# Second half of each head attended behind its scores, ahead of the projection units and the transposes

**Profile.** How to read it: one execution, slowest core, us unless ns; L and a number is a source line. 1 busy time by engine, 2 the same in 40 slices (tenths; PEclk the granted TensorE clock), 3 DMA queues, 4 the chain that set the end, 5 groups by cost and what they waited for, 6 DMA issues and landing times. The chain is left out here.

```text
span 825.1 us, 13373 instructions
## 1 busy us (share of the span) xinstructions
PE 816.6 (99%) x4298; PEld 690.8 (84%) x4298; DVE 549.0 (67%) x1314; ACT 459.4 (56%) x1109; POOL 447.0 (54%) x319
## 2 busy tenths in 40 slices
PE   9999999999999999999999999999999999999998
PEld 7788888888888888888888898888888888888886
DVE  5976486925463496747474567788777777774675
ACT  4745363646363555536362576767776676654332
POOL 0187446361616264454431475877777767763565
PEclk9999999999999999999999999999999999999999
DMA  6365869787484618596859798778787878762011
GB/s 254 130 227 192 293 223 363 282 287 261 160 285 159 243 54 312 199 354 225 324 226 303 259 359 269 269 267 295 264 290 262 288 269 279 251 233 78 0 39 65
DMA packets 108356, 193.70 MB, mean 235 GB/s; under 512 B 8704, under 2 KB 51840, under 8 KB 108288
## 3 DMA queue, kind: packets, MB, share of 16 engines
q1 hardware_dynamic: 108288, 192.86, 66.8%
HBM read 118.38 MB, written 74.45 MB: 234 GB/s over the span
## 5 line engine op out<-in xcount | busy, mean ns | idle before, releaser
L775 POOL TENSOR_TENSOR w_lo<-w_raw,w_hi 128x1024 fp32r<-128x1024 f32 x33 | 81.8, 2479 | 195.8 <-ACT w_hi L922 195.8
L1071 ACT ACTIVATE probs<-probs,neg_max 128x128 f32<-128x128 f32 x256 | 99.3, 390 | 51.9 <-DVE neg_max L1516 51.7
L811 POOL TENSOR_TENSOR probs<-probs,prob_scale 128x512 f32<-128x512 f32 x64 | 66.6, 1041 | 80.5 <-DVE prob_scale L1527 78.3
L1814 PE MATMUL chain<-t_hi,w_hi 128*128 128x512 f32 x256 | 100.0, 391 | 0.0
L1816 PE MATMUL chain<-t_hi,w_lo 128*128 128x512 f32 x256 | 99.6, 389 | 0.0
L1815 PE MATMUL chain<-t_lo,w_hi 128*128 128x512 f32 x256 | 99.6, 389 | 0.0
L922 ACT ACTIVATE w_hi<-w_raw 128x1024 fp32r<-128x1024 f32 x59 | 62.4, 1059 | 63.8 <-PE extra L1816 52.1
L803 POOL TENSOR_TENSOR full_bias<-mask_bias,pos_bias 128x1024 f32<-128x1024 f32 x32 | 76.5, 2390 | 32.8 <-DMA pos_bias<-in_bias 17.2
L1814 PE MATMUL extra<-t_hi,w_hi 128*128 128x512 f32 x192 | 74.9, 390 | 0.0
L1815 PE MATMUL extra<-t_lo,w_hi 128*128 128x512 f32 x192 | 74.7, 389 | 0.0
L1816 PE MATMUL extra<-t_hi,w_lo 128*128 128x512 f32 x192 | 74.7, 389 | 0.0
(11 more groups left out here) (234 smaller groups left out, 2051.8 us busy)
## 6 DMA issues: line engine op xcount, KB each, us to landing
w_ring<-wo_scr SPq DMA_DIRECT2D x42, 512.0 KB, 5.8
kT<-k_scr SPq DMA_DIRECT2D x32, 512.0 KB, 4.1
qT<-q_scr SPq DMA_DIRECT2D x32, 512.0 KB, 5.4
v<-v_scr SPq DMA_DIRECT2D x32, 512.0 KB, 4.4
wo_scr<-t_sum SPq DMA_DIRECT2D x27, 512.0 KB, 3.4
v_scr<-dve_out SPq DMA_DIRECT2D x48, 256.0 KB, 4.1
k_scr<-dve_out SPq DMA_DIRECT2D x48, 256.0 KB, 3.2
q_scr<-dve_out SPq DMA_DIRECT2D x48, 256.0 KB, 4.4
```

What stands on the lines that cost most here:

```text
L775: pool.tensor_tensor(w_lo[i][:, :], w_from[i][:, :], w_hi[i][:, :].bitcast(F32), ALU.subtract).then_inc(w_lo_made[i], 1)
L811: pool.tensor_tensor(probs[p][:, a:b, :], probs[p][:, a:b, :], prob_scale[:, p, a:b].unsqueeze(2).broadcast_to([P, HALF, P]), ALU.mult).th ...
L1071: ins = act.activation(probs[p][:, b, :], probs[p][:, b, :], ACT.Exp, bias=neg_max[:, p, b:b + 1], scale=-1.0, accum_out=sums[:, p, b:b + 1])
L1814: pe.matmul(to, lh, rh, start=start, stop=False, skip_group_check=True)
```

**Starting point.**

- median of 3 runs: 826.88 us (826.11 to 827.05)
- the profiled execution: 826.93 us, span 825.1 us
- granted TensorE clock in it: 1.0
- TensorE matmuls busy: 816.6 us (99%), 4298 instructions
- VectorE busy: 549.0 us (67%)
- ScalarE busy: 459.4 us (56%)
- GpSimd busy: 447.0 us (54%)

**Task.**

```python
x = x + jnp.tanh(g_xattn[0]) * _L0_xattn_ref(_layernorm(x), ctx, mask, position_bias, ln_weight, w_q, w_k, w_v, w_out)

# in _L0_xattn_ref, after the projections h_q, h_k, h_v
score = jnp.einsum('bqhd,bkhd->bhqk', h_q, h_k) + position_bias[None]
score = jax.nn.softmax(jnp.where(m, score, -jnp.inf), axis=-1)
attn = jnp.einsum('bhqk,bkhd->bqhd', jnp.where(m, score, 0.0), h_v).reshape(b, lq, H * DH)
out = attn @ w_out.T
```

**Change tried.** In TensorE's program the second half of head h is attended right behind the scores of its step, and the units behind and the transposes of head h+1 follow it; before, it came after them. In ScalarE's program the rounding of that half goes ahead of the two copies of head h+1's transposed probabilities. VectorE's and GpSimd's programs are as they were.

```diff
@@ ScalarE @@
                 first_half_rounded(h)
+                second_half_rounded(h)
                 if h + 1 < H:
                     copy_probsT(h + 1, 0)
                     copy_probsT(h + 1, 1)
-                second_half_rounded(h)
                 if 0 < h and h + 2 < H:
                     exp_scores(h + 2, 1)
@@ TensorE @@
                 attend(h, 0)
                 if 0 < h and h + 2 < H:
                     make_scores(h + 2, 1)
+                attend(h, 1)
                 todo = [(h + 1, b) for b in range(B)] if h + 1 < H else []
                 for item in behind:
                     todo = put_out_next(item, todo)
                 for head, b in todo:
                     turn_one(head, b)
-                attend(h, 1)
```

**After the run.** Change in run time: +1.4%.

The changed kernel takes 838.16 us (median of 4 runs, 838.00 to 838.22) against 826.90 us (826.11 to 827.05): 1.0141 times the time before, 95% interval 1.0129 to 1.0152, so 11.3 us slower. The profiled execution took 838.22 us, span 836.4 us, at a granted clock of 1.0 as before.

What follows compares the result with a forecast made beforehand. TensorE was taken to bound the kernel throughout, busy 816.6 of 825.1 us. Waits of 10 x 0.62 + 1.4 = 7.6 us, less 1.0 us of old waits, gave about 6.6 us more: 833.5 us, range 828.0 to 837.0.

Steps and rivals of the forecast that it cites:

- The mechanism: TensorE's moved second half finds its bank held by the head before until VectorE takes its rest; work alone gains little.
- The price of an ordinary pair: Behind a pair's second head, the moved matmuls wait from 614.13 to 614.75: some 0.62 us of new idle time.
- All the paired steps together: Eleven heads behind a pair's second head: 10 x 0.62 + 1.4 = 7.6 us, less 1.0 us, about 6.6 us more.
- The step with a single tile ahead: One of the eleven heads, with a single tile ahead, may wait about 1.4 us for its bank.
- Step 8: One of the ten other steps behind a pair's second head, each put at 0.62 us of new waiting.
- the 1.0 us of old waits for sums: TensorE's waits before the attending matmuls, which ScalarE's earlier rounding can remove: 1.0 us taken off the cost.
- What VectorE's chain waits for: VectorE must first add the units behind, moved later by up to 1.06 us, so its first sum stays about at 609.59.
- The step that failed: The count of heads that wait: eleven, all where the head before was the second of its pair, 7.6 us together.

**Why the direction was right and the size was not.**

A step is one turn of the loop over the heads, counted from the start of one head's first attending matmul to the next. A rest is what VectorE forms by reading the attended bank behind ScalarE's rounding.

**The mechanism: right.** The prediction held that the work alone could gain little, and that the moved half would find its bank still held by the second half of the head before. TensorE's matmuls were busy 816.6 of 825.1 us before and 818.8 of 836.4 us after: no work was saved, and the kernel became 11.3 us slower. The main cause is that TensorE now reaches the second half's bank before VectorE has read the last head's result out of it. The idle time ahead of the attending matmuls rose from 1.0 to 9.4 us, and 9.0 us of the latter end with VectorE's rests. Moved only in the 12 steps in which VectorE does not read that bank late, the half costs nothing (827.2 against 827.0 us); moved only in the 12 steps behind the second head of a pair, it costs 8.0 us.

**The price of an ordinary pair: near, and partly by luck.** The prediction charged 0.62 us, from the end of the scores to the end of VectorE's rest in the kernel before. Nine steps are 0.61 us longer. But in the changed kernel the rest ends only 0.38 us after the half could have started (619.94 against 619.56, which is 0.11 us behind the start of the last score matmul). The other 0.2 us are 0.15 us from the end of the rest to the start of the half, and 0.07 us at the half's second matmul; the prediction had neither.

**All the paired steps together: near, by errors that cancel.** They were put at 6.6 us and came to 6.8. The step with a single tile ahead (step 6) was put at 1.4 us and lost 0.85, because an old wait of 0.7 us for a sum went in the same step. Step 8, put at 0.62, lost 1.42. Of the 1.0 us of old waits for sums only that 0.7 went; the other 0.3 stayed. The steps 7 and 9 gave back 0.66 us that nobody had put in: most of it are short waits of the projection units for VectorE's adds, which are gone there.

**What VectorE's chain waits for: right.** The prediction asked whether ScalarE's earlier rounding would pull VectorE's chain forward, and said no, because VectorE must first add the units behind and these move later. The changed kernel's VectorE waits 1.04 us for such a unit, adds it, and takes the sum directly behind.

**The step that failed: the cost was summed over eleven heads, all of them behind the second head of a pair.** The plain heads, those outside the pairs, were put at nothing, without a reason. VectorE takes the rest of a plain head's second half just as late, in the next step behind the adds, and these steps lost too: 1.9 us in steps 1 to 4 (1.44 of it in step 2), 0.82 us in step 30, and 0.76 us at the last head. Step 29 lost 0.89 us by another wait: the units behind were now followed directly by the matmuls that put the finished blocks back, which wait for the last unit's add; the second half had stood between. That is 4.4 us in all; with the 6.8 us of the paired steps and 0.1 ahead of the first head it makes the measured 11.3 us. With the plain heads' steps left as they were, the kernel was 3.3 us faster (834.9 us); less than 4.4, because the regular paired steps then lose 0.77 us each and not 0.61.

**What the prediction did not see: reading the bank earlier does not bring the time back.** When VectorE was made to read the bank earlier, the waits for the rests went (none or 0.6 us left of 9.0), yet the kernel took 836.0 us, or 834.7 us with one add kept in its place, not 827. Waits now stood ahead of the projection units, whose banks VectorE emptied later: in the second of these two kernels 7.7 us at their first weight loads. In the old order the second half, eight matmuls, stood after the units behind and ahead of the next step's units, and a likely reading is that it also gave VectorE time for its adds. That is not shown. With VectorE's old order the half left that place in the 12 steps behind a first head, and nothing was lost (827.2 us); and VectorE's new order was not run with TensorE's old one, so that what it costs by itself stays open. So does whether some order of VectorE's work would avoid both kinds of waits.

**ScalarE's part.** Its order alone, with TensorE as before, costs 2.9 us: by the edit the copies of the transposed probabilities then stand behind a rounding that waits for the late second half. Through which of the later waits the 2.9 us come was not followed. Together with TensorE's move it costs nothing: without it the kernel takes 839.0 us, with it 838.2 us.

The Trainium skill, in "Perfetto Trace Analysis", Optimization Strategy, says that the same gap repeating on the engine that should be saturated can mean that there is not enough SBUF or PSUM for the next tile. The trace agrees: nine gaps of 0.36 us stand 19.23 us apart, at a bank of which each half has only one.

**What to carry to other kernels.**

Before moving work earlier on an engine that is busy throughout, look at what the other engines do while that work runs: here the units and transposes ahead of the half were the time in which VectorE read the half's bank. Then go through every step of the loop for the same late reader, the odd ones at both ends too; a price that came within 0.01 us for the regular steps missed two fifths of the loss, because the plain heads were not counted. And when freeing one buffer earlier removes a wait but not the time, look at the other buffers that the same engine empties: here the new waits stood there.

**What the runs showed that was not expected.**

A short wait costs TensorE more than the idle time that the profile shows. In the nine regular steps of the changed kernel (every second one from step 10 to 26) the idle time ahead of the moved half is 0.36 us, but the start-to-start distance to the matmul before is 0.64 us where it is 0.11 us without a wait, and the next one is 0.18 us instead of 0.11: the step is 0.61 us longer. The records of these matmuls last 275 ns and overlap, so the tail of the last one hides part of the wait. That TensorE's busy time rose by 2.2 us with the same 4298 instructions fits this: records that no longer overlap count for more.
